# Attention scores of a transformer block as three products of rounded upper parts and remainders

**Trace summary.** One profiled execution on the slowest core, in us unless ns is written; L12 is line 12 of the kernel. 1 busy time (PEld: TensorE's weight loads), 2 busy tenths in 40 slices (PEclk: granted clock), 3 DMA queues, 4 the chain that ended last, 5 costly groups with the idle time before them and its releaser, 6 DMA issues. The chain is left out here.

```text
span 1134.3 us, 20067 instructions
## 1 busy us (share of the span) xinstructions
PE 1001.2 (88%) x6720; PEld 715.8 (63%) x6720; DVE 789.1 (70%) x2107; ACT 756.3 (67%) x1866; POOL 722.7 (64%) x548
## 2 busy tenths in 40 slices
PE   2889999999999999999999999999998618999960
PEld 2556676567666666766676667666665418889850
DVE  4697868887888688688868886888688223344425
ACT  4578868886888788688868886888677113343413
POOL 4666657795788578767867796779557021555560
PEclk8799999999999999999999999999999857999985
DMA  4930000000000000000000000000000011334317
GB/s 151 329 91 2 1 2 1 8 10 3 1 9 12 2 1 13 8 1 3 10 8 1 6 13 4 1 8 12 1 1 14 1 44 48 104 116 122 117 41 222
DMA packets 54039, 43.79 MB, mean 39 GB/s; under 512 B 4999, under 2 KB 48302, under 8 KB 53696
## 3 DMA queue, kind: packets, MB, share of 16 engines
q1 hardware_dynamic: 49344, 35.07, 10.2%
q0 software_dynamic: 4608, 7.62, 1.9%
HBM read 23.49 MB, written 21.05 MB: 39 GB/s over the span
## 5 line engine op out<-in xcount | busy, mean ns | idle before, releaser
L574 DVE CUSTOM_DVE_ANT_0 bank_s<-bank_s,hidden 128x128 f32<-128x128 f32 (+3 forms) x512 | 239.5, 513 | 118.1 <-PE bank_s L830 117.1
L693 ACT ACTIVATE prob<-bank_s,negm 128x128 f32<-128x128 f32 (+3 forms) x512 | 263.9, 524 | 6.9 <-DVE negm L574 6.7
L425 POOL TENSOR_TENSOR swp<-sc,sinw 128x512 f32<-128x512 f32 x128 | 163.8, 1301 | 91.2 <-DVE sc L632 91.1
L830 PE MATMUL bank_s<-qkT 64*128 64x128 f32 (+3 forms) x1024 | 209.3, 486 | 0.7 <-ACT prob L693 0.7
L873 PE MATMUL bank_t<-ident,prob 128*128 128x128 f32 x1280 | 189.4, 279 | 6.2 <-DVE probT L553 6.2
L414 POOL TENSOR_TENSOR rstd<-ssv,half 128x16 f32<-128x16 f32 x64 | 186.6, 2916 | 5.0
L716 ACT ACTIVATE raw<-bank_m 128x384 f32<-128x384 f32 x248 | 121.5, 490 | 97.0 <-PE bank_m L852 96.9
L407 POOL TENSOR_TENSOR rot<-rot,swp 128x1024 f32<-128x1024 f32 x64 | 153.7, 2402 | 35.5 <-DVE rot L590 34.3
L873 PEld LDWEIGHTS bank_t<-ident,prob 128*128 128x128 f32 x1280 | 143.9, 141 | 35.0 <-DVE probT L553 16.6
L894 PE MATMUL bank_o<-probT,raw 128*64 128x512 f32 (+3 forms) x1024 | 154.1, 443 | 7.9 <-DVE taken L526 5.4
L1113 POOL DMA_INDIRECT results<-ye,goal x80 | 78.6, 983 | 96.5 <-DVE ye L1188 76.7
(11 more groups left out here) (128 smaller groups left out, 1739.1 us busy)
## 6 DMA issues: line engine op xcount, KB each, us to landing
w<-in_w SPq DMA_DIRECT2D x32, 256.0 KB, 3.0
packed<-empty SPq DMA_DIRECT2D x10, 516.0 KB, 5.8
xe<-packed SPq DMA_DIRECT2D x16, 322.5 KB, 4.1
results<-empty SPq DMA_DIRECT2D x8, 512.0 KB, 7.0
rows<-results SPq DMA_DIRECT2D x16, 256.0 KB, 3.8
x<-in_x SPq DMA_DIRECT2D x8, 256.0 KB, 2.8
out<-rows SPq DMA_DIRECT2D x8, 256.0 KB, 3.3
wqkv<-in_wqkv SPq DMA_DIRECT2D x1, 1536.0 KB, 6.6
```

Source lines behind the costliest of these rows:

```text
L425: last = g.tensor_tensor(out=dst[:, :, :, lo:lo + D // 2], in0=src[:, :, :, hi:hi + D // 2], in1=tab[:, :, None, lo:lo + D // 2].to_broadc ...
L574: v.tensor_tensor_reduce(out=bank_s[:, q % 2, h, 0:(q + 1) * P], in0=bank_s[:, q % 2, h, 0:(q + 1) * P], in1=hidden[:, T - (q + 1) * P:T], ...
L693: return a.activation(prob_tile(h, q), bank_s[:, q % 2, h, 0:(q + 1) * P], ACT.Exp, scale=-1.0, bias=negm[:, q, h:h + 1], accum_out=psums[ ...
L830: last = t.matmul(bank_s[:, q % 2, h, 0:keys], qkT[D * h:D * h + D, par, 0, q * P:keys], qkT[D * h:D * h + D, par, 1, 0:keys], start=True, ...
```

**Timings so far.**

- median of 3 runs: 1134.53 us (1134.26 to 1135.21)
- profiled execution: 1136.09 us, span 1134.3 us
- busy in the span: PE 88%, PEld 63%, DVE 70%, ACT 67%, POOL 64%
- 60 to 800 us, steps of attention alone: busy of 740 us: PE 719.19, PEld 484.70, DVE 603.90, ACT 586.82, POOL 548.20; granted clock 1.00
- L830 (scores) in the span: 209.3 us busy in 1024 matmuls, two records for each float32 product

**Computes.**

```python
B, T, C = x.shape                      # 8, 512, 128
H, D = (N_HEADS, HEAD_DIM)             # 16, 64
qkv = jnp.einsum('btc,oc->bto', x, wqkv)
...
q = _rope(_rmsnorm(q, q_norm_w), cos, sin)
k = _rope(_rmsnorm(k, k_norm_w), cos, sin)
scale = D ** (-0.5)
attn = jnp.einsum('bhtd,bhsd->bhts', q, k) * scale
attn = jnp.where(causal, attn, -jnp.inf)
attn = jax.nn.softmax(attn.astype(jnp.float32), axis=-1).astype(q.dtype)
out = jnp.einsum('bhts,bhsd->bhtd', attn, v)
```

**Patch.** The copy of q and k out of PSUM now writes a rounded upper part (float32r), and VectorE subtracts it from PSUM to form a remainder, for each half; the second of these subtractions stands in VectorE's order behind the peaks of the last row of scores and ahead of its copy of transposed probabilities. Each score is the sum of three float32r products, upper by upper, upper by remainder and remainder by upper, with the two heads alternating. Whatever waited for the copy of a half (the scores, the next transposes into bank_m, the next step's first projection) now waits for its remainder.

```diff
--- before.py
+++ after.py
@@ -176,7 +176,8 @@
         sc = sba("sc", [P, TPB, 2 * P])
         rot = sba("rot", [P, TPB, 2 * P])
         swp = sba("swp", [P, TPB, 2 * P])
-        qkT = sba("qkT", [P, 2, 2, T])
+        qkT_hi = sba("qkT_hi", [P, 2, 2, T], F32R)
+        qkT_lo = sba("qkT_lo", [P, 2, 2, T], F32R)
         negm = sba("negm", [P, TPB, 2])
         psums = sba("psums", [P, 2, TPB, 2])
         rinv = sba("rinv", [P, TPB, 2])
@@ -256,6 +257,7 @@
         s_rope = sem("s_rope")
         s_qkTp = sem("s_qkTp")
         s_qkT = sem("s_qkT")
+        s_qklo = sem("s_qklo")
         s_scores = sem("s_scores")
         s_negm = sem("s_negm")
         s_exp = sem("s_exp")
@@ -576,6 +578,14 @@
                                     in1=hidden[:, T - (q + 1) * P:T], scale=1.0, scalar=3.0e38, op0=ALU.add, op1=ALU.min,
                                     accum_out=negm[:, q, h:h + 1]).then_inc(s_negm, 1)
 
+                    def qk_low(w):
+
+                        if has_unit(step, 1):
+                            wait(dve, s_qkT, n * 2 + (3 + w))
+                            up, part = 1 - step.parity, slice(w * (T // 2), (w + 1) * (T // 2))
+                            v.tensor_tensor(out=qkT_lo[:, up, :, part], in0=bank_m[:, :].rearrange("p (a k) -> p a k", a=2),
+                                            in1=qkT_hi[:, up, :, part], op=ALU.subtract).then_inc(s_qklo, 1)
+
                     peaks(0)
                     probs_out(step, 0)
                     if has_unit(step, -1):
@@ -623,7 +633,9 @@
                         place_tokens(b)
                     if step.norm(4):
                         split_normed(b + 2)
+                    qk_low(0)
                     peaks(3)
+                    qk_low(1)
                     probs_out(step, 3)
                     if has_unit(step, 2):
 
@@ -720,7 +732,7 @@
 
                         if has_unit(step, 1):
                             wait(act, s_qkTp, n * 2 + (3 + w))
-                            a.activation(qkT[:, up, :, w * (T // 2):(w + 1) * (T // 2)],
+                            a.activation(qkT_hi[:, up, :, w * (T // 2):(w + 1) * (T // 2)],
                                          bank_m[:, :].rearrange("p (a k) -> p a k", a=2), ACT.Copy).then_inc(s_qkT, 1)
 
                     projected(0)
@@ -823,12 +835,13 @@
                         if not has_unit(step, 0):
                             return
                         if q in (0, 2):
-                            wait(pe, s_qkT, n * 2 + (1 + q // 2))
+                            wait(pe, s_qklo, n * 2 + (1 + q // 2))
                         wait(pe, s_exp, n * 4 + (q - 1))
                         keys = (q + 1) * P
-                        for h in range(2):
-                            last = t.matmul(bank_s[:, q % 2, h, 0:keys], qkT[D * h:D * h + D, par, 0, q * P:keys],
-                                            qkT[D * h:D * h + D, par, 1, 0:keys], start=True, stop=True)
+                        for i, (left, right) in enumerate(((qkT_hi, qkT_hi), (qkT_hi, qkT_lo), (qkT_lo, qkT_hi))):
+                            for h in range(2):
+                                last = t.matmul(bank_s[:, q % 2, h, 0:keys], left[D * h:D * h + D, par, 0, q * P:keys],
+                                                right[D * h:D * h + D, par, 1, 0:keys], start=(i == 0), stop=(i == 2))
                         last.then_inc(s_scores, 1)
 
                     def project(i):
@@ -842,7 +855,7 @@
                         if n < 0:
                             wait(pe, s_raw, 4 * (n + 1) + i + 1 if n > -2 else 0)
                         elif i == 0:
-                            wait(pe, s_qkT, n * 2 + 2)
+                            wait(pe, s_qklo, n * 2 + 2)
                         else:
                             wait(pe, s_raw, n * 4 + (8 + i))
                         bank = projection_bank(n, i, bank_s, bank_m)
@@ -911,7 +924,7 @@
                         if not has_unit(step, 1):
                             return
                         if w:
-                            wait(pe, s_qkT, n * 2 + 3)
+                            wait(pe, s_qklo, n * 2 + 3)
                         else:
                             wait(pe, s_rope, n + 2)
 
```

**After the run.** Run time went up by 5.5%.

| | before | after |
|---|---|---|
| median | 1134.87 us | 1197.99 us (1195.47 to 1199.4) |
| span of the profiled execution | 1134.3 us | 1195.5 us |
| VectorE busy | 70% | 73% (872.4 us) |
| matmuls of the scores, first to last | 209.33 us | 189.86 us |

The kernel became slower by 63.1 us, ratio 1.0554, 95% interval 1.0535 to 1.0574. The matmuls of the scores did become shorter, by 19.5 us in all; the time was lost elsewhere.

The account below looks back on a forecast made before the run. TensorE's fixed order was taken to set the step, with VectorE close behind. About 0.9 us of delay less 0.3 us of shorter scores, times 64 steps, gave 38 us, taken as 44 for short products: 1178 us, between 1148 and 1212.

Parts of the forecast that it names:

- TensorE waits for VectorE at the end of a step: From the last row's peaks VectorE runs back to back; TensorE's transposes of probabilities already wait 0.20 us for its copy.
- The first subtraction costs 0.2 us a step: After ScalarE's copy: ends 0.2 us behind the start of the peaks; the rest lies in VectorE's 1.69 us idle time.
- also holds back the second transposes: At the first subtraction: the transposes of the second half are held back too; no size was given.
- The second subtraction costs its 0.65 us in full: Right ahead of the copy TensorE waits for, and freeing the bank for the first projection: 0.65 us added per step.
- The shorter scores give 0.3 us a step back: On TensorE: three float32r products take 1.4 ns a key instead of 1.7, about 0.3 us over a step's 1,280 keys.
- Weight loads might make short products slow: In TensorE's scores: weight loads may set the pace of short products, raising the expected loss from 38 to 44 us.
- the other terms: Per step of attention: about 0.9 us later from the subtractions less 0.3 us of shorter scores, 0.6 us, 38 us in all.
- The way to the other side: Subtractions fall wholly into VectorE's idle time, TensorE keeps 0.3 us a step, 20 us: 1115 us; chance of faster 0.10.

Follow-up runs that it names:

- the products alone: Changed kernel without subtractions: each score is three times the upper parts' float32r product, all waits on ScalarE's copy; 1124.23 us, ratio 0.992 to the kernel before.

**Why the prediction was right in direction and 20 us short.**

The change made the kernel 63.1 us slower, 1197.99 us; forecast were 1178 us, in a range of 1148 to 1212 us. **The main cause is the place of the two remainder subtractions in the order of work.** With the subtractions and the old float32 scores the kernel took 1196.67 us, as much as with the whole change. VectorE can start the first only when ScalarE's copy of the upper part is done, so most of the idle time that it had before passes unused: from 60 to 800 us about 1.7 us a step before and still 1.3 us with the change. Both then stand between that copy and results that other engines wait for: bank_m for TensorE's next transposes and next projection, the copies of transposed probabilities, and the scaled q and k from which GpSimd's rotation starts. The amount of work on VectorE was not the cause: 1.20 us a step of additional VectorE work put into its idle time ahead of the last row's peaks left the time at 1125.65 us, where it was 1124.23 us without it.

Step by step:

- *TensorE waits for VectorE at the end of a step, and a later result there delays it.* Right. In a plain step TensorE idled 0.52 us before the second transposes and 0.49 us before the first projection, both ended by a remainder, and the step grew from 11.88 to 12.87 us.
- *The first subtraction costs 0.2 us a step: it begins at the end of ScalarE's copy, most of it lies in VectorE's idle time, and the last row's peaks start 0.2 us later.* Right for the peaks, too small for the step. In a plain step the peaks start 1.35 us after the scores of row 3, before 1.18. But the subtraction also holds back the second transposes, which was named and put at nothing: they start 1.49 us after the scores of row 3, before 1.06 and with the products alone 0.90. With this subtraction added to the products alone the kernel went from 1124.23 to 1150.81 us: 26.6 us, or 0.4 us in each of 64 steps.
- *The second subtraction costs its 0.65 us in full, ahead of the copy that TensorE waits for and of the first projection.* Right, and slightly low: with it the kernel went from 1150.81 to 1197.99 us, 47.2 us or 0.74 us a step.
- *The shorter scores give 0.3 us a step back, 19 us.* This step failed. The matmuls of the scores did shrink by 19.5 us, from 209.3 to 189.9 us, but with the subtractions out of the way the kernel gained 9.5 us from it (1133.72 to 1124.23 us), and beside the subtractions nothing. TensorE merely reaches the wait earlier: from the scores of row 3 to the transposes it took 1.48 us with float32 scores and 1.49 us with three products. A saving on one engine, taken from its busy time, was set against a delay that the same engine spends waiting. How much each term missed depends on the order in which the parts are put in: with the subtractions first it is this one, by all of its 19 us; with the products first it misses by 10 us, and the first subtraction by 14.
- *Weight loads might make short products slow, so 44 us rather than 38.* Not what cost the time: a row of 128 keys became a little longer (0.55 us busy instead of 0.49), but the products alone were faster in total. These 6 us brought the forecast nearer to the measured time by luck. Unrounded, the other terms are 0.55 us a step, 35 us.
- *The way to the other side: all of the subtractions in idle time, 1115 us.* Idle time does take up work that can start early, as 1.20 us a step of reduction with one SBUF input showed, but not a subtraction that waits for ScalarE's copy.

How the loss divides: when ScalarE's copy alone frees bank_m, the kernel took 1175.76 us, so holding the bank is worth some 22 us. With the second subtraction also moved behind the first copy of probabilities it took 1166.63 us, and the rest of the loss shows as waits for the next copy of probabilities (0.28 us in a plain step) and for GpSimd's rotation (0.20 us). In a plain step that move itself brought nothing (12.64 us against 12.65). These parts depend on each other and are not a sum of independent prices. Both of these runs read SBUF only for the subtractions, and in the first of them 15 of GpSimd's scatter issues took 1.4 us instead of 1.03, so its 1175.76 us may be a few us too long. Whether the real remainders can be formed without loss in another place was not tried.

**What to carry to other kernels.**

Idle time of an engine is only of use to work whose inputs are there when it begins: look up what ends the idle time and when the new work's last input arrives, rather than comparing busy shares. When one engine's time for a product is shortened and the same change makes it wait for another engine, do not simply subtract the saving from the delay: here all of it was spent waiting. A second reader of a PSUM bank delays all that waits for the bank, not just the user of the new result: here some 22 us of the 63.

**What the runs showed of the hardware.**

VectorE and GpSimd held each other up when VectorE read two inputs from SBUF. With two such subtractions in VectorE's idle time, in a step with scatters GpSimd's small addition ssv took 0.61 us instead of 0.22, its power rstd 3.26 us instead of 2.93 and the issue of the scatter (an indirect DMA) 1.97 us instead of 1.03. The issue ran beside VectorE's sc, the scaling of q and k, which also reads two SBUF tensors, and it matters which began first. With the products alone the issue began first; with the two subtractions sc did:

```profile
571.46 1.03 POOL L115 DMA_INDIRECT packed<-xn,scatter_at  x1 [0.20 <-issue]
...
571.54 1.22 DVE L632 TENSOR_TENSOR sc<-raw,rstd 128x1024 f32<-128x1024 f32 x1
```

```profile
575.57 1.23 DVE L643 TENSOR_TENSOR sc<-raw,rstd 128x1024 f32<-128x1024 f32 x1 [0.40 <-POOL rstd L415]
...
575.74 1.97 POOL L115 DMA_INDIRECT packed<-xn,scatter_at  x1 [0.20 <-issue]
```

From 60 to 800 us all 18 issues beside sc took 1.03 or 1.04 us in the first case and all 17 took 1.97 or 1.98 in the second. In the kernel before, too, the 24 issues that began after VectorE's rot (the rotation's first product) took 1.80 to 1.97 us. In the other direction rot took 2.65 us in place of 1.77:

```profile
564.67 2.52 POOL L426 TENSOR_TENSOR swp<-sc,sinw 128x512 f32<-128x512 f32 x2
...
565.64 2.65 DVE L599 TENSOR_TENSOR rot<-sc,cosw 128x1024 f32<-128x1024 f32 x1
```

GpSimd's two multiplications swp (the rotation's second product) ran from 564.67 to 567.19 us there, and rot ended at 568.29 us, 1.10 us behind them. In the kernel before they ended at 545.89 us and rot at 546.96 us, 1.07 us behind them. The end of rot followed the end of GpSimd's work, not its own start. The Trainium skill, "SBUF — State Buffer", section "Who interferes with whom", says that a VectorE instruction with two SBUF inputs contends with a GpSimd instruction that reads SBUF, for a port pair that one of them locks. These rows agree that one waits for the other. In the run with the two subtractions rot waited through both of GpSimd's multiplications, though the second began only at about 565.9 us, behind rot's recorded start. The reduction with a single SBUF input in the same place left GpSimd's times as they were (rstd 2.93 us, scatter 1.03 us), and the subtraction of the change itself, with one input in PSUM, too (rstd 2916 ns on average, 2917 before).

In this kernel float32r scores of short rows gained nothing: in the products alone a row of 128 keys took 0.55 us busy for three products of both heads, against 0.49 us for float32, and one of 512 keys 0.96 against 1.13 us.
